# FP4 weights rounded in their own orientation and turned as values, and the floors of h placed in PSUM by ScalarE

## What was changed

Weights: the operand is now the moving one and the constant matrix the stationary one, so one matmul of 384 columns stands for three of 128, and the grid is not turned. VectorE multiplies it by the block scales (read as a broadcast, not widened) into `w_value`, TensorE turns the values, and ScalarE copies them to `w_t`. ScalarE's three `widen_weight` calls go. Floors of h: ScalarE copies a column that holds the floor, broadcast to 384 columns, into the bank; TensorE's `hidden_floor` is no longer called. `x1_floor` writes 384 columns instead of 256. The lists of calls of all four engines are also put in another order.

```diff
@@ -61,6 +61,7 @@
 GATE, UP, DOWN = range(3)
 PACK_COLUMNS = P + 2 * HEADS + 1
 WARM_UP = 9
+PLACED_FLOORS = (0, 1, 2, 3,)
 
 
 def build(nc, x, w_kv_in, pack_in, bias_rows_in, w_ffn_in, rope_in, q_tables_in, rows_in, out):
...
@@ -111,6 +112,7 @@
+        floor_column = sb("floor_column", [P, 1])
...
@@ -156,8 +158,7 @@
-        w_wide = sb("w_wide", [P, 3, HIDDEN_PAD])
-        w_scale_t = sb("w_scale_t", [P, 3, HIDDEN_PAD])
+        w_value = sb("w_value", [P, 3, HIDDEN_PAD])
...
@@ -271,9 +272,8 @@
-        w_wide_done = sem("w_wide_done")
-        w_scale_turned = sem("w_scale_turned")
-        w_scale_t_done = sem("w_scale_t_done")
+        w_value_done = [sem(f"w_value_done{a}") for a in range(3)]
+        w_turned = sem("w_turned")
...
@@ -293,6 +293,7 @@
+        h_floor_placed = [sem(f"h_floor_placed{t}") for t in range(TILES)]
...
@@ -444,9 +445,10 @@
 
             def weight_values(a):
                 dve.wait_ge(w_grid_product, a + 1)
-                dve.wait_ge(w_scale_t_done, a + 1)
-                nc.vector.scalar_tensor_tensor(out=w_t[:, a], in0=grid_lane[w_lane[a]][:, 0:HIDDEN_PAD], scalar=-FLOOR,
-                                               in1=w_scale_t[:, a], op0=ALU.add, op1=ALU.mult).then_inc(w_t_done, 1)
+                nc.vector.scalar_tensor_tensor(out=w_value[:, a].rearrange("p (b k) -> p b k", k=FP4_BLOCK),
+                                               in0=grid_lane[w_lane[a]][:, 0:HIDDEN_PAD].rearrange("p (b k) -> p b k", k=FP4_BLOCK),
+                                               scalar=-FLOOR, in1=spread_blocks(w_scale[:, a], W_BLOCKS),
+                                               op0=ALU.add, op1=ALU.mult).then_inc(w_value_done[a], 1)
 
             def centred_pair(j):
                 return guarded(x1_c[:, j, 1:1 + PAIR * X_GUARDED])
...
@@ -508,6 +510,7 @@
                 nc.vector.memset(ones[:, :], 1.0)
                 nc.vector.memset(eps_z[:, :], EPS_Z / P)
                 nc.vector.memset(shift_tile[:, :], QK_SHIFT)
+                nc.vector.memset(floor_column[:, :], FLOOR)
                 nc.vector.memset(floor_row[:, :], FLOOR_PART).then_inc(vector_consts, 1)
 
             set_constants()
...
@@ -518,40 +521,40 @@
             rope_keys(0)
             weight_amax(GATE)
             weight_amax(UP)
+            weight_amax(DOWN)
             key_heads()
+            place_eps(0)
             rope_keys(1)
-            weight_amax(DOWN)
+            place_eps(1)
+            weight_scales()
             invert_denominators(0)
-            weight_scales()
+            invert_denominators(1)
+            widen_z(0)
+            widen_z(1)
             mask_heads()
-            widen_z(0)
-            invert_denominators(1)
-            place_eps(0)
-            place_eps(1)
-            place_eps(2)
-            widen_z(1)
             queries_over_den(0)
+            queries_over_den(1)
             even_queries(0)
             odd_queries(0)
-            queries_over_den(1)
+            odd_queries(1)
+            place_eps(2)
+            place_eps(3)
             even_queries(1)
-            place_eps(3)
-            odd_queries(1)
+            weight_values(GATE)
             times_gamma(0)
             times_gamma(1)
-            weight_values(GATE)
+            weight_values(UP)
             add_attention(0)
             add_attention(1)
+            x1_amax(0)
             times_gamma(2)
-            x1_amax(0)
+            x1_ratio(0)
             times_gamma(3)
-            x1_ratio(0)
-            weight_values(UP)
+            weight_values(DOWN)
             add_attention(2)
+            x1_values(0)
             add_attention(3)
-            x1_values(0)
             x1_amax(1)
-            weight_values(DOWN)
             x1_ratio(1)
             hidden(0)
             hidden_amax(0)
...
@@ -562,13 +565,13 @@
             hidden_inverse(1)
             hidden(2)
             hidden_amax(2)
-            hidden(3)
             hidden_inverse(2)
             hidden_values(0)
+            hidden(3)
             hidden_amax(3)
+            hidden_values(1)
             hidden_inverse(3)
             hidden_ratio(3)
-            hidden_values(1)
             hidden_values(2)
             hidden_values(3)
 
...
@@ -676,8 +679,8 @@
             set_pads()
             set_power()
             make_identity()
+            make_centring()
             make_head_mask()
-            make_centring()
             in_rstds(0)
             in_rstds(1)
             turn_keys(0)
...
@@ -688,21 +691,21 @@
             weight_ratio(DOWN)
             add_beta()
             res_rstds(0)
+            widen_x1(0)
             res_rstds(1)
-            widen_x1(0)
-            x1_means()
             x1_rstds(0)
             widen_x1(1)
             x1_rstds(1)
+            x1_means()
             widen_hidden(0)
             hidden_below(0)
             pool_hidden_ratio(0, 1)
-            widen_hidden(1)
             hidden_below(1)
             pool_hidden_ratio(1, 2)
-            widen_hidden(2)
+            widen_hidden(1)
             hidden_below(2)
             pool_hidden_ratio(2, 3)
+            widen_hidden(2)
             widen_hidden(3)
 
         @block.scalar
...
@@ -731,11 +734,6 @@
                 act.wait_ge(rope_loaded, 16)
                 nc.scalar.mul(rope[:, :, 2 * COUPLES:], rope[:, :, 0:COUPLES], -1.0).then_inc(rope_done, 1)
 
-            def widen_weight(a):
-                act.wait_ge(w_scale_done, 1)
-                nc.scalar.copy(w_wide[:, a].rearrange("p (b k) -> p b k", k=FP4_BLOCK),
-                               spread_blocks(w_scale[:, a], W_BLOCKS)).then_inc(w_wide_done, 1)
-
             def lifts():
                 act.wait_ge(identity_done, 1)
                 nc.scalar.mul(plus_lift[:, :], identity[:, :], LIFT)
...
@@ -750,9 +748,9 @@
                 act.wait_ge(kv_c_product, 1)
                 nc.scalar.copy(flat(kv_c[:, :, :]), kv_bank[:, P:3 * P]).then_inc(kv_c_done, 1)
 
-            def weight_scale_t(a):
-                act.wait_ge(w_scale_turned, a + 1)
-                nc.scalar.copy(w_scale_t[:, a], scale_lane[w_lane[a]][:, 0:HIDDEN_PAD]).then_inc(w_scale_t_done, 1)
+            def keep_weight(a):
+                act.wait_ge(w_turned, a + 1)
+                nc.scalar.copy(w_t[:, a], scale_lane[w_lane[a]][:, 0:HIDDEN_PAD]).then_inc(w_t_done, 1)
 
             def res_variance(t):
                 act.wait_ge(res_product, t + 1)
...
@@ -808,6 +806,15 @@
             def hidden_scale_t(t):
                 act.wait_ge(h_scale_turned, t + 1)
                 nc.scalar.mul(h_scale_t[:, t], scale_lane[h_lane[t]][:, 0:HIDDEN_PAD], 1.0 / FP4_MAX).then_inc(h_scale_t_done, 1)
+
+            def place_hidden_floor(t):
+                if t < PAIRS:
+                    act.wait_ge(xq_t_done, t + 1)
+                else:
+                    act.wait_ge(hq_t_done, t - 1)
+                act.wait_ge(vector_consts, 1)
+                nc.scalar.copy(grid_lane[h_lane[t]][:, 0:HIDDEN_PAD], floor_column[:, 0:1].to_broadcast([P, HIDDEN_PAD])
+                               ).then_inc(h_floor_placed[t], 1)
 
             def load_gelu():
                 act.wait_ge(power_set, 1)
...
@@ -843,69 +850,70 @@
 
             start_loads()
             load_gelu()
-            lifts()
-            place_biases(0)
             centre_input(0)
             centre_input(1)
+            place_biases(0)
+            lifts()
             centre_input(2)
             place_biases(1)
             keep_xn(0)
             keep_xn(1)
             negative_sines()
+            keys(0)
+            values(0)
+            keys(1)
             centre_input(3)
-            keys(0)
-            keys(1)
+            values(1)
             queries(0)
-            values(0)
-            values(1)
+            queries(1)
+            load_silu()
             mean_of_beta()
-            queries(1)
             centre_beta()
-            load_silu()
-            widen_weight(GATE)
-            widen_weight(UP)
+            weight_square(GATE)
             keep_kv()
-            weight_square(GATE)
-            widen_weight(DOWN)
             weight_square(UP)
-            weight_scale_t(GATE)
+            weight_square(DOWN)
             res_variance(0)
             res_variance(1)
             centre_gamma(0)
             centre_gamma(1)
             res_variance(2)
+            x1_variance(0)
+            keep_weight(GATE)
             res_variance(3)
-            weight_square(DOWN)
+            keep_weight(UP)
+            x1_square(0)
             centre_gamma(2)
-            x1_variance(0)
-            weight_scale_t(UP)
+            x1_scale_t(0)
             centre_gamma(3)
-            x1_square(0)
-            x1_scale_t(0)
-            weight_scale_t(DOWN)
             x1_variance(1)
             x1_variance(2)
+            keep_weight(DOWN)
+            silu_of(0)
             x1_variance(3)
-            silu_of(0)
             x1_square(1)
```

(90 more changed lines are left out.)

## The program it belongs to

```python
q = gelu(x @ Wq.T + bq) + 0.21
k = gelu(x @ Wk.T + bk) + 0.21
v = x @ Wv.T + bv
z = 1.0 / (einsum('bhnd,bhd->bhn', qh, kh.mean(axis=2)) + 1e-06)
kv = einsum('bhnd,bhne->bhde', krh * scale, vh * scale)
out = einsum('bhnd,bhde->bhne', qrh, kv) * z[..., None]
...
def fp4_quant_dequant(x):        # blocks of 16 along the last dimension
    scale = maximum(max(abs(xb)) / 6.0, 1e-12)
    xn = xb / scale
    return _GRID[searchsorted(_MID, abs(xn))] * sign(xn) * scale
def fp4_linear(x, w):
    return einsum('bsk,nk->bsn', fp4_quant_dequant(x), fp4_quant_dequant(w))
h = silu(fp4_linear(x, w_gate)) * fp4_linear(x, w_up)
return fp4_linear(h, w_down)
...
x = x + attention(layernorm(x)); x = x + ffn(layernorm(x))
```

## Baseline

| | before |
|---|---|
| time, median of 3 runs | 39.31 us (39.25 to 39.33) |
| the profiled execution, its own time | 39.21 us |
| its span, slowest core | 37.4 us (cores 36.7 to 37.4) |
| TensorE matmul (PE) busy | 32.6 us (87% of the span) |
| VectorE (DVE) busy | 25.7 us (69%) |
| ScalarE (ACT) busy | 26.5 us (71%) |
| GpSimd (POOL) busy | 18.3 us (49%) |
| chain of waits that ended last | PE 67%, DVE 9%, DMA 8%, ACT 6% |

### Its profile

One profiled execution on the slowest core, in us unless ns is written; L12 is line 12 of the kernel. 1 busy time (PEld: TensorE's weight loads), 2 busy tenths in 40 slices (PEclk: granted clock), 3 DMA queues, 4 the chain that ended last, 5 costly groups with the idle time before them and its releaser, 6 DMA issues.

```text
span 37.4 us, 833 instructions; the slowest of 8 cores (36.7 to 37.4 us)
## 1 busy us (share of the span) xinstructions
PE 32.6 (87%) x238; PEld 24.6 (66%) x238; DVE 25.7 (69%) x85; ACT 26.5 (71%) x79; POOL 18.3 (49%) x47
## 2 busy tenths in 40 slices
PE   1999996999999999999990799999999999999500
PEld 1333363588778698789970697665668996999300
DVE  0700897400899989999999979798998999390000
ACT  0695099539897996996799995972487999923400
POOL 3968077000071649997729509807879791000000
PEclk9999999999999999999999999999999999999999
DMA  0079685999870000000000000000000000200231
GB/s 0 0 157 306 108 116 136 287 292 268 279 294 22 0 0 0 0 0 0 9 18 0 9 0 0 0 0 0 0 0 0 0 0 18 65 6 0 70 111 30
DMA packets 2548, 2.43 MB, mean 65 GB/s; under 512 B 240, under 2 KB 2416, under 8 KB 2544
## 3 DMA queue, kind: packets, MB, share of 16 engines
q1 hardware_dynamic: 2400, 2.25, 23.0%
q10 hardware_dynamic: 144, 0.13, 1.0%
HBM read 2.11 MB, written 0.26 MB: 64 GB/s over the span
## 4 chain that ended last, share of the span: by engine, by line
PE 67%; DVE 9%; DMA 8%; ACT 6%; issue 3%; DVEq 0%
DMA x_in<-in_x 8%; PE bank L1111 7%; PE bank L1029 7%; PE bank L1073 7%; PE bank L1083 6%; PE bank L939 5%; PE bank L1020 4%; PE bank L966 3%; PE bank L1023 3%; PE bank L1021 3%; PE bank L1014 3%; PE bank L1005 3%; PE bank L930 3%; PE bank L950 3%; DVE stats L337 2%
## 5 line engine op out<-in xcount | busy, mean ns | idle before, releaser
L915 PE MATMUL bank<-const-bfloat16-1.0 128*128 128x512 bf16 x13 | 5.5, 579 | 0.8 <-PEq L1238 0.8
L915 PEld LDWEIGHTS bank<-const-bfloat16-1.0 128*128 128x128 bf16 x13 | 1.8, 142 | 3.3 <-issue 3.3
L628 POOL TENSOR_TENSOR k_turned<-k_rope 128x256 f32<-128x256 f32 x2 | 1.5, 726 | 5.0 <-DVE k_rope L367 5.0
L801 ACT ACTIVATE silu<-bank,x_rstd 128x352 f32<-128x352 f32 x4 | 2.2, 550 | 1.8 <-PE bank L1073 1.8
L367 DVE SCALAR_TENSOR_TENSOR k_rope<-k,rope 128x256 f32<-128x256 f32 x4 | 1.5, 419 | 2.5 <-ACT k L719 2.5
L1073 PE MATMUL bank<-w_t,xq_t 128*128 128x352 f32 x8 | 3.1, 472 | 0.0
L1111 PE MATMUL bank<-w_t,hq_t 128*128 128x128 f32 x24 | 3.1, 279 | 0.0
L1083 PE MATMUL bank<-w_t,xq_t 128*128 128x352 f32 x8 | 3.1, 466 | 0.0
L1111 PEld LDWEIGHTS bank<-w_t,hq_t 128*128 128x128 f32 x24 | 2.8, 192 | 0.0
L1014 PE MATMUL bank<-floor_row,const-bfloat16-1.0 128*128 128x384 bf16 (+1 forms) x9 | 2.8, 315 | 0.0
L504 DVE SCALAR_TENSOR_TENSOR hq_t<-bank,h_scale_t 128x384 f32<-128x384 f32 x4 | 2.2, 554 | 0.7 <-ACT h_scale_t L810 0.6
(11 more groups left out here) (136 smaller groups left out, 106.8 us busy)
## 6 DMA issues: line engine op xcount, KB each, us to landing
w_ffn<-in_w_ffn SPq DMA_DIRECT2D x3, 192.0 KB, 5.7
q_tables<-in_q_tables SPq DMA_DIRECT2D x1, 512.0 KB, 6.6
rope<-in_rope SPq DMA_DIRECT2D x1, 256.0 KB, 5.8
out<-y SPq DMA_DIRECT2D x4, 64.0 KB, 1.6
x_in<-in_x ACTq DMA_DIRECT2D x1, 128.0 KB, 3.2
x_in<-in_x SPq DMA_DIRECT2D x1, 128.0 KB, 3.0
bias_rows<-in_bias_rows SPq DMA_DIRECT2D x1, 128.0 KB, 3.4
w_kv<-in_w_kv SPq DMA_DIRECT2D x1, 128.0 KB, 4.1
```

The lines of the kernel that those rows point to most:

```text
L915: return nc.tensor.matmul(to[:, :], nc.const_aps.tensor(1.0, [P, P], BF16), nc.const_aps.tensor(1.0, [P, 512], BF16), start=True, stop=True)
```

## On the chip

The edit cost 1.2% of the run time.

The changed kernel takes 39.72 us (median of 6 runs, 39.55 to 41.33), the kernel before 39.32 us (median of 6, 39.06 to 39.73). The ratio is 1.0125 with a 95% interval of 1.0078 to 1.0172: slower by 1.25%. The two medians by themselves lie 0.40 us apart, 1.0%.

What follows compares the result with a forecast made beforehand. TensorE was taken to bound the FFN. Floors of h take 0.64 us off it, ScalarE pays back about 0.55 us, and 0.15 us was expected left: 39.31 - 0.15 = 39.16 us, range 38.6 to 39.7 us.

Steps and rivals of the forecast that it cites:

- I count the stretch up to the gate products as unchanged: Everything ahead of the FFN's gate products: the prediction counted no gain and no loss of time there.
- The gain in the last stage: Last stage: floors of h take 0.64 us off TensorE, ScalarE pays back about 0.55 us, 0.15 us expected left.
- The price of a copy: Floors of h on ScalarE: each 384-column copy costs 490 ns like the scale copies, four cost 1.96 us.
- The tail turns from TensorE-bound to ScalarE-bound: Last stage: two added copies, 0.98 us, exceed ScalarE's free 0.43 us, so ScalarE becomes the bound.
- The comparison of ScalarE's busy time with a window of 4.65 us: FFN, 28.40 to 33.05 us: ScalarE is busy 4.22 us, so 0.43 us is free for added copies.
- The rival in the prediction: Tail: third floor's copy delays last tile's ratio, square, grid, values by 490 ns; 39.6 us; chance of slower 0.36.
- The weights as values: Weight products: three wide matmuls cost about 0.48 us per weight, like nine narrow ones, giving TensorE almost nothing.

## Review

### Why the prediction was wrong

The prediction was 39.16 us, 0.15 us faster, with a range of 38.6 to 39.7 us. Measured were 39.72 us, slower by 1.25%. The main cause: in the new order of the first stage TensorE loses its clock for about 3.4 us on a third of the cores, which sets them back by 1.2 us or more, and the slowest core sets the time; with the clock kept the kernel takes 38.70 us.

**The step that failed** was "I count the stretch up to the gate products as unchanged". It took the full clock of the profile before as given and did not ask what the new order does to TensorE's work between 10 and 13 us. That order puts the two groups of denominators, products of 16 and 32 columns, side by side from 11.3 to 12.8 us, with no keys times values between them, and moves the weight floors ahead of both. On 22 of 64 cores the granted clock then fell; on the three that the profile shows, to 0.50 (1.2 GHz) for 3.4 us from 13.1 to 13.6 us on. A fallen core reaches its first gate product 16.0 us after the first copy of its turned input, the others after 14.76 to 15.32 us, before the change after 15.34 to 15.90 us. Each of the eight executions had a fallen core, and the slowest sets the time.

That this is the main cause is shown by four runs. Two 512-column products put just ahead of the denominators kept every core at 0.994 or more and brought 38.70 us, ratio 0.9826 (0.9730 to 0.9921) to the kernel before. On the same chip the changed kernel without them, its floors of h back on TensorE, had fallen cores in five of five executions. The same two products 4 us earlier did not hold the clock: cores fell in four of five executions, and the time was 39.91 us; the fifth, in which none fell, took 38.74 us. And TensorE's new first-stage order put into the kernel before, with nothing else, lost the clock in four of four executions, against two of seven without it: 42.27 us, ratio 1.0805 (1.0677 to 1.0932), a part of which is a worse schedule at full clock.

That it is the light work ahead of the fall which loses the clock is argued from the place where the two products help, and not shown by itself. With TensorE's first-stage order of before put back into the changed kernel, keys times values stood between the two groups again, and still cores fell in five of five executions (41.95 us), one at about 12.9 us, before the second group began.

The Trainium skill, page "TensorE: Matmul & The Clock Gate", Part 1, says that half rate is the default and that activity releases it. The levels of 0.50 and 1.00 in the windows agree, and so does the clock kept by added work, in the one place of the two that were tried.

**The same step was also wrong the other way.** Cores that keep their clock reach the first gate product about 0.5 us sooner than before (14.95 against 15.48 us on core 0). Without the loss of clock this would have been the larger of the two gains. It takes the new lists together: TensorE's new order alone in the kernel before made that stretch longer (16.19 us on the cores that kept their clock, against 15.34 to 15.90 us), and so did TensorE's old order in the changed kernel (15.94 to 16.10 us).

**The gain in the last stage was right in direction and undersized.** The prediction had 0.64 us off TensorE and 0.55 us of it paid back by ScalarE; it expected 0.15 us to be left, where its own terms leave 0.09. The stage went from 12.93 to 12.65 us on core 0, 0.28 us instead of 0.15. With the floors of h put back on TensorE, each just ahead of its grid, it took 13.14 us: the copies save 0.49 us, so at most 0.15 us was paid back and not 0.55. The rest of the change costs that stage 0.21 us (13.14 against 12.93 us). The price of a copy was as forecast, 481 ns against 490.

**"The tail turns from TensorE-bound to ScalarE-bound" did not happen.** ScalarE is busy 4.75 of 5.13 us in the hidden stage, but TensorE has no gap there (5.13 of 5.13) and the chain of waits stays on it until the copy of the last output. The comparison of ScalarE's busy time with a window of 4.65 us looked at a sum, not at a wait; the chain has no ScalarE piece in that window.

**The rival in the prediction**, its way to a slower kernel, was that the copy of the third floor pushes the last tile's ratio, square, grid and values back by 490 ns. The slower outcome came, but not by that way: on core 0 the values of tile 3 end at 33.02 us, 11.35 us after the first gate product, against 11.16 us before, 0.19 us later, and still the stage is shorter, as 12 products stand behind them instead of 18.

**The weights as values** gave TensorE nothing to speak of, as forecast: the wide products cost 323 to 332 ns each by their records, start 0.16 to 0.17 us apart, and VectorE's product took 550 ns (553 before). With the first lists of all engines as before and the new weights kept, two executions of four kept the clock on all cores, about as the kernel before on that chip (four of seven); so nothing speaks for these products as the cause, but so few executions can't exclude a part in it.

**What stays open:** why the same list falls on some cores and not on others, and how light the stretch has to be. The kernel before is itself near the edge: cores fell in 5 of 14 executions beside the experiments, and then it took 41.77 to 42.77 us, longer than the changed kernel, which has fallen cores in every execution and a median of 39.72 us. The mean over those 14 is 40.5 us, over the eight executions of the changed kernel 40.0 us. So the loss of 1.25% is that against executions in which the kernel before keeps its clock; how the two compare over many executions on one chip was not measured.

### What to carry to other kernels

When a change reorders TensorE's list, look at the granted clock of every core and at what the engine runs ahead of each stage, not at the slowest core of one good profile: a gain of about 0.7 us, had with the clock kept, was turned into a loss of 0.4 us by a third of the cores at half clock for 3.4 us. Two wide products into an unused bank, placed just ahead of the products of few columns, held the clock here at next to no cost; try them in more than one place, since the same ones 4 us earlier did nothing. A budget of busy time for the engine that takes over work is not what it adds to the chain: it gave 0.55 us here, and at most 0.15 us was paid.

### What the runs showed of the hardware

The clock fell while TensorE's records show it without a gap. On core 5 of the changed kernel the windows, with weight loads, read (busy us of PE, PEld, DVE, ACT, POOL, then clock):

```profile
9.00:11.00 2.00, 2.00 (x15) 1.77 (x14) 2.00 (x5) 1.49 (x5) 0.73 (x1) 1.00 0.84 307
11.00:12.30 1.30, 1.30 (x10) 0.96 (x9) 1.27 (x8) 0.74 (x2) 0.23 (x1) 1.00 0.04 16
12.30:15.80 3.50, 3.50 (x22) 3.50 (x23) 3.22 (x11) 2.33 (x6) 3.33 (x6) 0.65 0.00 0
```

The matmul busy share gave no warning of this fall. The Trainium skill, page "Trainium Kernel Development and Optimization", section "Performance Expectations", calls it a bad metric of how near a kernel is to its roofline, since matmuls are pipelined; here it is 100% in the windows on both sides of the fall, at either clock, which agrees.

At half clock a 384-column product of the weights took 0.53 us by its record instead of 0.33 us, and a 128-column product of the centring 0.42 us instead of 0.28 us (cores 5 and 0). The falls in the profiles had two lengths. At a mean clock of 0.951 to 0.956 half clock lasted about 3.4 us, and the core reached its first gate product 1.2 to 1.9 us after the quickest core of its execution, both counted from the first copy of the turned input. At 0.915 it lasted about 6.8 us, and the core came 2.2 to 2.9 us late (with TensorE's new first-stage order in the kernel before, 18.40 us on core 6 against 16.20 us on core 7, which kept its clock). Mean clocks of 0.86 to 0.87 came too, in executions without a profile.
